# One field of the last tile fetched by single rows on SyncE, weights loaded from ScalarE's queue

**Trace summary.** The page is one execution under the profiler, slowest core; times in us unless marked ns, Lnnn a source line. Parts: engine busy times, 40 slices in busy tenths (PEclk is TensorE's granted clock), DMA queues, the critical chain, the costliest instruction groups (busy, mean ns, idle before and its releaser), DMA issues.

```text
span 106.6 us, 2528 instructions
## 1 busy us (share of the span) xinstructions
PE 100.8 (95%) x1015; PEld 71.1 (67%) x1019; DVE 73.5 (69%) x191; ACT 45.4 (43%) x109; POOL 62.6 (59%) x72
## 2 busy tenths in 40 slices
PE   4989999999999999999999999999899979998991
PEld 4834445454545444546996668999799959996790
DVE  5199999999999999999924950059705970069601
ACT  4280677260513321321708916099209951196020
POOL 2177777777777777777777777777777730000000
PEclk9999999999999999999999999999999999999999
DMA  1999968374745658992221122121121110000000
GB/s 27 227 325 402 366 238 263 87 188 158 232 128 129 228 144 235 368 331 75 62 55 51 49 52 55 49 75 52 51 55 49 52 49 6 0 6 0 0 0 1
DMA packets 6796, 13.12 MB, mean 123 GB/s; under 512 B 1904, under 2 KB 4080, under 8 KB 6784
## 3 DMA queue, kind: packets, MB, share of 16 engines
q1 hardware_dynamic: 4560, 8.56, 24.1%
q0 software_dynamic: 2080, 4.26, 14.9%
q10 hardware_dynamic: 144, 0.13, 1.0%
HBM read 12.95 MB, written 0.00 MB: 121 GB/s over the span
## 4 chain that ended last, share of the span: by engine, by line
POOL 56%; issue 19%; PE 11%; DMA 6%; ACT 4%; POOLq 1%; DVE 0%; DVEq 0%
POOL rows L237 56%; PE pZ L308 4%; DMA idx<-ids 4%; ACT zT L488 3%; PE pT L337 3%; DMA rows<-tbl,idx 2%; PE pG L354 2%; POOLq L81 1%; PE pH L354 1%; PE pG L345 1%; PE pH L327 0%; PE pG L327 0%; DVE h L468 0%; ACT h L516 0%; PE pT L251 0%
## 5 line engine op out<-in xcount | busy, mean ns | idle before, releaser
L237 POOL DMA_INDIRECT rows<-tbl,idx x65 | 61.8, 951 | 23.0 <-issue 19.5
L442 DVE TENSOR_SCALAR hot<-ids_all,row_s 128x512 bf16<-128x512 int16 x78 | 25.3, 393 | 2.3 <-DMA ids_all<-ids_small 2.3
L488 ACT ACTIVATE vec<-pZ 128x512 f32<-128x512 f32 (+1 forms) x8 | 10.4, 1304 | 28.4 <-PE pZ L285 28.4
L488 ACT ACTIVATE zT<-pZ 30x96 f32<-30x96 f32 x64 | 15.4, 241 | 16.3 <-PE pZ L308 15.5
L451 DVE COPY_PREDICATED zT<-take_s,pZ 32x96 f32<-32x96 int32 x16 | 4.2, 263 | 22.2 <-ACT zT L488 21.8
L308 PE MATMUL pZ<-vec 128*64 128x54 f32 x512 | 15.8, 223 | 0.3 <-DVE zT L456 0.3
L308 PEld LDWEIGHTS pZ<-vec 128*64 128x64 f32 x512 | 15.3, 138 | 1.1 <-ACT vec L488 0.7
L275 PE MATMUL pZ<-hot,raw 128*128 128x512 bf16 x61 | 15.0, 379 | 0.7 <-DVE hot L442 0.3
L280 PE MATMUL pZ<-hot,rest 128*128 128x512 bf16 x63 | 15.1, 379 | 0.1
L285 PE MATMUL pZ<-hot,low 128*128 128x512 bf16 x64 | 15.1, 379 | 0.0
L453 DVE COPY_PREDICATED zT<-take_s,pZ 30x96 f32<-30x96 int32 x48 | 12.5, 260 | 0.9
(11 more groups left out here) (53 smaller groups left out, 77.6 us busy)
## 6 DMA issues: line engine op xcount, KB each, us to landing
raw<-small SPq DMA_DIRECT2D x9, 512.0 KB, 4.1
ids_all<-ids_small SPq DMA_DIRECT2D x9, 128.0 KB, 4.6
rows<-tbl,idx POOLq DMA_INDIRECT x65, 3.2
w1z_s<-w1z SPq DMA_DIRECT2D x1, 768.0 KB, 6.6
w_s<-w SPq DMA_DIRECT2D x1, 512.0 KB, 7.3
raw<-small SPq DMA_DIRECT2D x1, 384.0 KB, 4.4
dnT<-dense SPq DMA_DIRECT2D x1, 256.0 KB, 6.0
w1d_s<-w1d SPq DMA_DIRECT2D x1, 256.0 KB, 5.4
```

What stands on the lines that cost most here:

```text
L237: pool.indirect_dma_start(rows[:, t, f, :], None, tables[f], bass.IndirectOffsetOnAxis(ap=idx[:, t, f:f + 1], axis=0)).then_inc(got[t][c], 16)
L442: dve.tensor_scalar(hot[:, n % RING, :], ids_all[:, o, :], row_s[:, k:k + 1], None, ALU.is_equal).then_inc(hot_done, 1)
L488: return act.activation(to, of, ACT.Copy)
```

**Old kernel.**

| what | value |
|---|---|
| median of 3 runs | 108.06 us |
| profiled execution, its own time | 108.36 us |
| profiled execution, span | 106.6 us |
| TensorE busy | 100.8 us (95%) |
| GpSimd gathers, 65 | 61.8 us, mean 951 ns |
| VectorE busy | 73.5 us (69%) |
| ScalarE busy | 45.4 us (43%) |
| granted TensorE clock | 1.0 in all slices |
| share of GpSimd's gathers in the chain that ended last | 56% |

**Computes.**

```python
# dense [512, 128]; ids [512, 26]; tables of 1000 to 125000 rows x 128 floats
e = stack([tbl_f[ids[:, f]] for f in range(26)], axis=1)
T = concatenate([dense[:, None, :], e], axis=1)          # 512 x 27 x 128
Z = einsum('bnd,bmd->bnm', T, T)[:, iu0, iu1]            # 351 products per sample
h = relu(concatenate([Z, dense], axis=1) @ W_top1 + b_top1)   # 479 -> 512
h = relu(h @ W_top2 + b_top2)                                 # 512 -> 256
y = h @ W_top3                                                # 256 -> 1
```

**Modification.** The last field of tile 3's fourth chunk is no longer gathered on GpSimd. SyncE loads its 128 ids into registers, 16 at a time, and issues one transfer of 512 bytes for each row: eight behind each table load from the fifth on, and the other 80 behind the last table. TensorE waits for all 128 before it transposes that chunk. The weights are issued from ScalarE's queue after the fifth and sixth picked table. The second activation of tile 2's first layer is placed ahead of the last quarter of tile 3's spread.

```diff
+OWN_FIELD = CHUNKS[NT - 1][3][-1]
+LOADED = 16
+STEP = 8
...
+            def load_ids(first):
+                _, at = nc.values_load_multi_w_load_instructions(
+                    own_idx[:, first:first + LOADED], engines=[mybir.EngineType.SP], min_val=0,
+                    max_val=tables[OWN_FIELD].shape[0] - 1,
...
+            def fetch(first, at):
+                for i, r in enumerate(at):
+                    sp.dma_start(rows[first + i:first + i + 1, NT - 1, OWN_FIELD, :],
+                                 tables[OWN_FIELD][bass.ds(r, 1), :]).then_inc(own_got, 16)
...
-            sp.dma_start(take_s[:, :], take).then_inc(take_in, 16)
-            sp.dma_start(w1d_s[:, :], w1d).then_inc(w1_in, 16)
-            sp.dma_start(w1z_s[:, :, :], w1z).then_inc(w1_in, 16)
+                if o == 2:
+                    sp.dma_start(own_idx[:, :], own_ids).then_inc(own_ids_in, 16)
+                if o == RAW:
+                    sp.wait_ge(own_ids_in, 16)
+                if o >= RAW:
+                    first = (o - RAW) * STEP
+                    if first % LOADED == 0:
+                        at = load_ids(first)
+                    fetch(first, at[first % LOADED:first % LOADED + STEP])
+            for first in range((NH - RAW) * STEP, P, LOADED):
+                fetch(first, load_ids(first))
...
                     for f in fields:
+                        if (t, f) == (NT - 1, OWN_FIELD):
+                            continue
                         pool.indirect_dma_start(
...
-                pe.wait_ge(got[t][c], 16 * len(CHUNKS[t][c]))
+                own = t == NT - 1 and OWN_FIELD in CHUNKS[t][c]
+                pe.wait_ge(got[t][c], 16 * (len(CHUNKS[t][c]) - own))
+                if own:
+                    pe.wait_ge(own_got, 16 * P)
...
+            def load(o):
+                if o == 4:
+                    act.dma_start(take_s[:, :], take).then_inc(take_in, 16)
+                    act.dma_start(w1d_s[:, :], w1d).then_inc(w1_in, 16)
+                    act.dma_start(w1z_s[:, :, :], w1z).then_inc(w1_in, 16)
+                if o == 5:
+                    ...
...
             relu1(2, 0)
+            relu1(2, 1)
             spread_even(3, range(Q - 1, Q))
-            relu1(2, 1)
```

More of the change, by code:

```diff
@@ L77, in fold, with build @@
     return odd, third, where
-def build(nc, ids, ids_small, take, dense, small, tables, w1z, w1d, w2, b2, w3, out):
+def build(nc, ids, own_ids, ids_small, take, dense, small, tables, w1z, w1d, w2, b2, w3, out):
     with ExitStack() as ctx:
@@ L89, in sem @@
             return ctx.enter_context(nc.semaphore(name))
+        own_idx = sb("own_idx", [1, P], I32)
         idx = sb("idx", [P, NT, NL + 1], I32)
@@ L140, in build @@
         ids_in = sem("ids_in")
+        own_ids_in = sem("own_ids_in")
+        own_got = sem("own_got")
         ids_all_in = [sem(f"ids_all_in{o}") for o in range(NH)]
@@ L201, in _ @@
         def _(sp):
+            def load_ids(first):
+                _, at = nc.values_load_multi_w_load_instructions(
+                    own_idx[:, first:first + LOADED], engines=[mybir.EngineType.SP], min_val=0,
+                    max_val=tables[OWN_FIELD].shape[0] - 1,
+                    skip_runtime_bounds_check_because="ids index this table in the reference")
+                return at
+            def fetch(first, at):
+                for i, r in enumerate(at):
+                    sp.dma_start(rows[first + i:first + i + 1, NT - 1, OWN_FIELD, :],
+                                 tables[OWN_FIELD][bass.ds(r, 1), :]).then_inc(own_got, 16)
             sp.dma_start(idx[:, :, :], ids).then_inc(ids_in, 16)
@@ L213, in _ @@
                     sp.dma_start(dnT[:, :], dense).then_inc(dense_in, 16)
-            sp.dma_start(take_s[:, :], take).then_inc(take_in, 16)
-            sp.dma_start(w1d_s[:, :], w1d).then_inc(w1_in, 16)
-            sp.dma_start(w1z_s[:, :, :], w1z).then_inc(w1_in, 16)
-            sp.dma_start(w2_s[:, :, :], w2.rearrange("(k p) n -> p k n", p=P)).then_inc(small_in, 16)
-            sp.dma_start(b2_s[:, :], b2.broadcast_to([P, N2])).then_inc(small_in, 16)
-            sp.dma_start(w3_s[:, :], w3.broadcast_to([P, N2])).then_inc(small_in, 16)
+                if o == 2:
[9 more added lines that the diff above has]
+                fetch(first, load_ids(first))
             sp.wait_ge(y_done, NT)
@@ L516, in relu1 @@
                 act.activation(h1[:, i * C1 // 2:(i + 1) * C1 // 2, :], pL[t][i], ACT.Relu).then_inc(act1, 1)
+            def load(o):
[4 more added lines that the diff above has]
+                if o == 5:
+                    act.dma_start(w2_s[:, :, :], w2.rearrange("(k p) n -> p k n", p=P)).then_inc(small_in, 16)
+                    act.dma_start(b2_s[:, :], b2.broadcast_to([P, N2])).then_inc(small_in, 16)
+                    act.dma_start(w3_s[:, :], w3.broadcast_to([P, N2])).then_inc(small_in, 16)
             act.dma_start(ids_all[:, 0:1, :],
@@ L544, in _ @@
                     keep(t, c)
+                load(o)
             act.wait_ge(picked_first, 1)
@@ L617 @@
         words[o, :filled] = x[f"tbl_{f}"]
+    ids = np.ascontiguousarray(x["ids"][:, gathered].reshape(P, NT, NL + 1)[paired])
     arrays = {
-        "ids": np.ascontiguousarray(x["ids"][:, gathered].reshape(P, NT, NL + 1)[paired]),
+        "ids": ids,
+        "own_ids": np.ascontiguousarray(ids[:, NT - 1, OWN_FIELD][None]),
         "ids_small": np.ascontiguousarray(
@@ L637 @@
     out = nc.dram_tensor("out", (B, 1), F32, kind="ExternalOutput").ap()
-    build(nc, ap["ids"], ap["ids_small"], ap["take"], ap["dense"], [ap["small"][o] for o in range(NH)],
+    build(nc, ap["ids"], ap["own_ids"], ap["ids_small"], ap["take"], ap["dense"], [ap["small"][o] for o in range(NH)],
           [ap[f"tbl_{f}"] for f in gathered], ap["w1z"], ap["w1d"],
```

**Forecast.** The prediction took GpSimd's gathers, 1.25 us apart, to bound the kernel where the change acts; one gather less, limited by ScalarE's copy, would start TensorE's last transpose 0.55 us sooner, giving 107.5 us, range 106.9 to 110.0.

**Effect.** The kernel needs nearly the same time, 0.41% more.

The changed kernel takes 108.44 us (median of 20 runs, 107.97 to 108.79) against 108.06 us of the kernel before on the same chip. The ratio is 1.0041, 95% interval 1.0029 to 1.0053: it is slower by 0.4%, where 107.5 us had been forecast. The profiled execution took 108.42 us with a span of 106.7 us.

The account below looks back on a forecast made before the run.

Parts of the forecast that it names:

- The step that failed: GpSimd's gathers, 1.25 us apart: with one gather less, the last lands 1.25 us earlier, near 86.6 us.
- the gain behind the gathers: TensorE's last transpose of tile 3, held by ScalarE's copy, starts at about 87.3 us, not 87.86: 0.55 us gained.
- the activation: Moving tile 2's activation gives nothing: the layer behind it waits for VectorE's last copy of tile 3, at 99.26 us.
- SyncE is in time: SyncE's rows end at 78 to 84 us, landing some 2 us more, just in time for about 86.6 us.
- The strongest fear: Register work spaces SyncE's rows 0.57 us apart, ending near 93 us; TensorE waits some 5 us, time about 113 us.

**Why the prediction was wrong.**

**The main cause.** The kernel was forecast to gain because GpSimd has one gather less; the gain was lost because GpSimd's gathers start later (the first at 5.55 us in place of 4.94) and the second one takes 1.73 us in place of 0.94. In the traces the fourth gather ends 1.43 us later than before (11.36 against 9.93 us), which is more than the 1.25 us of the gather that was taken away, so the last one starts at 85.52 us in place of 85.33. With all of the change but SyncE's 128 row transfers and what serves them, the last gather started at 84.03 us, and the kernel took 107.71 us in place of 108.44.

**Why the second gather is long.** In the traces of all eleven kernels, a gather that starts within the first table's two long subtractions on VectorE (about 1.2 us each) ends 0.81 to 0.82 us behind that subtraction, whether it started 0.29 or 1.09 us into it. Before, the second gather starts 0.25 us ahead of the first subtraction and takes 0.94 us. In the changed kernel it starts 0.29 us into it and takes 1.73 us, because the first gather starts 0.35 us behind VectorE's first operation and not 0.02 us ahead of it. When the second subtraction has ended, the changed kernel has three gathers in place of four: one gather, 1.24 us, is lost, as much as the change had saved. The other 0.19 us is that VectorE and TensorE are later too in the changed kernel's execution. That VectorE holds the gather is read from these times; no run moved its operations.

**What in SyncE's rows does it.** Neither loading the ids later (108.38 us, second gather 1.73 us) nor moving their buffer behind the others (108.33 us, 1.73 us) helped, and the load and the buffer alone, put into the kernel before, left it at 108.24 us, with a ratio of 1.0006 and a second gather of 0.95 us. The kernel with all 128 transfers at fixed addresses, which need no instructions between them, took 107.56 us with a second gather of 0.95 us. The same fixed transfers with two instructions ahead of each, which only test a semaphore that is already up, took 108.32 us with a second gather of 1.74 us. So the late start comes with the instructions that stand between SyncE's many transfers, register instructions and idle tests alike. The same tests behind all transfers left the second gather at 0.94 us (their 108.13 us, ratio 0.9988 with 0.9960 to 1.0017, decides nothing), and so did eight transfers with their register instructions. In the four kernels with the many instructions in between, the first gather starts 0.35 to 0.37 us behind VectorE's first operation and the second takes 1.73 to 1.74 us; in the other seven the first starts 0.00 to 0.03 us ahead of it, and the second takes 0.94 or 0.95 us. From the first gather's start to the last's it was 79.77 to 79.97 us in the four, and 79.13 to 79.14 us in the four others that have 64 gathers. None of the 44 runs of the four was shorter than 107.97 us; 32 of the 40 runs of those four others were.

Why the ids land later for GpSimd when SyncE's program holds instructions that run from 10.6 us on stays open. No load of instructions shows in any of the traces from 1 to 20 us, so that is not what can be seen to do it. The order in SyncE's program was shown to matter, by one trace of each kernel; why was not.

**What the gathers don't account for.** With a gather less and the early start, the chain that ended last holds no gather any more: it goes from the landing of the small tables' ids over ScalarE and TensorE. The time then follows TensorE. The seven transposes ahead of the last one started at 85.41 us in an execution of 107.27 us (fixed addresses), at 86.05 us in one of 107.90 us (no rows by SyncE) and at 86.31 us in one of 108.22 us (tests behind the transfers), and the last transpose 1.38 us behind them each time, held by ScalarE's copy. In the changed kernel they started at 86.29 us, so the last one could have started at about 87.67 us, an estimate from these 1.38 us; it started at 87.98. Of the 0.55 us between this and the 87.43 us without SyncE's rows, the gathers cost 0.31 us, then, and TensorE's own later start 0.24. With the ids loaded later the second gather took 1.73 us, and the last transpose still started at 87.69 us, as with the tests behind the transfers.

A gather lost and a gather saved leave the kernel where it was; they don't explain a median 0.38 us above it. Whether the change also makes the loads of the start land later, for TensorE too, was not shown. Nor was why the kernel before with 384 idle tests behind its loads took 108.65 us (ratio 1.0058, 1.0013 to 1.0103, from four runs) with a second gather of 0.94 us.

**The step that failed.** "One gather less lets the last one land 1.25 us earlier, near 86.6 us." This took the start of the gathers as untouched, since the change puts nothing of its own ahead of them but one small load. The last gather landed at 87.94 us (85.52 + 2.42), where it had landed at 87.82. The chain is a sum of a start and of 64 or 65 steps, and only the steps were counted, each at the same length; that a step can be longer by what VectorE does when it starts was not in it.

**What held: the gain behind the gathers.** It had been said that the last transpose would start at about 87.3 us, held by ScalarE's copy, and that 0.55 us would be gained of 1.25. Without SyncE's rows it started at 87.43 us, after 0.45 us of waiting for ScalarE, and tile 3's products started 0.41 us sooner, at 88.61 us. The median gained 0.38 us (107.71 against 108.09 us beside it; ratio 0.9974, interval 0.9946 to 1.0001, so not clear of noise). The mechanism was right and the size a little high. What was missing is that TensorE's chain then sets the time.

**What held: the activation.** Moving tile 2's activation was forecast to give nothing. The second layer of tile 2 waited 0.31 us for it before, and in the changed kernel it does not:

```profile
97.95 1.13 PE L354 MATMUL pH<-w_s,h 128*128 128x256 f32 x4 [0.31 <-ACT h L516]
```

```profile
96.69 1.95 PE L385 MATMUL pH<-w_s,h 128*128 128x256 f32 x8
```

But TensorE then waits 0.41 us for VectorE's last copy of tile 3, at 99.38 us (99.26 us before). The freed time turned into that wait.

**What held: SyncE is in time.** Its rows had been estimated to end at 78 to 84 us and to be needed at about 86.6 us. They ended at 81.57 us, and no transpose waited for them. Rows stood about 0.40 us apart, inside the 0.4 to 0.47 us assumed, and a load of 16 ids into registers took 1.16 to 1.24 us, where 1 us had been put in without a row to go by. The strongest fear, rows 0.57 us apart that end near 93 us and a wait of some 5 us, did not come about. (That sum left out the 2 us of landing; with them the wait for rows needed at 86.6 us would have been some 8 us, an estimate from its own terms.) The kernel became slower by another way, which the prediction did not have.

**Reading a gather's length.** The time that GpSimd shows for a gather is not the time to its data: the last one of the changed kernel took 0.94 us on the engine, and 2.42 us from its start to its landing. The Trainium skill, Perfetto Trace Analysis, section "DMA Instruction — SWDGE (GPSIMD)", states that the end shown for such a transfer is when its descriptors have been generated, not when the data has moved. These two numbers agree with that. So the 1.73 us of the second gather are not its data's way to SBUF; the third gather began 0.30 us behind them.

**What to carry to other kernels.**

When a chain is bound by one engine's equal steps, look at its start as well as at its pitch: a step saved at the end (1.25 us) is gone when the first steps are 1.43 us later. Compare the first few instructions of the bounding engine in both traces before blaming the new work, and see what the other engines execute at that moment: a gather that started 0.54 us later against VectorE met its subtraction and took 0.79 us longer. Here the new transfers cost nothing that could be measured; the late start came with the instructions between them. When one chain is shortened, look for the chain that takes over: here it was TensorE's. Work that is moved to an idle queue can act on others, so price it by a run with the new work left out, and by one with only its form changed.

**What the runs showed of the hardware that was not expected.**

- Two instructions ahead of each of SyncE's 128 single-row transfers, even idle ones, went with gathers that start 0.35 to 0.37 us behind VectorE's first operation, in place of 0.00 to 0.03 us ahead of it, and with a second gather of 1.73 to 1.74 us in place of 0.94 to 0.95. That gather had ended 2 us or more before the first of those transfers was issued (8.66 against 10.73 us with idle tests, 8.85 against 11.99 us in the changed kernel).
- A gather on GpSimd that started within one of VectorE's first two subtractions ended 0.81 to 0.82 us behind it in all eleven traces. That made gathers of 0.94 us last 0.95 to 1.03 us where they started near its end, and 1.73 us where one started 0.29 us into it.
- A register-addressed row needed this on SyncE (the view of the changed kernel's line 220; operation, count, duration in ns as least, median and largest, then first and last start in us), besides the loads of ids:

```profile
L220 SPq FUSED_REGOPS  x128: 37/37/46, 11.8 to 81.2; - x128
L220 SPq MOVE rows<-tbl x128: 29/29/29, 11.9 to 81.3; - x128
L220 SPq DMA_DIRECT2D rows<-tbl x128: 224/225/303, 12.0 to 81.3; - x128
```

  Eight such rows took 3.16 to 3.62 us, about 0.4 us each, and the last 88 with five loads of 16 ids took 43.02 us; eight at fixed addresses took 2.31 to 2.36 us.
- The start of the gathers differs between executions that have the same short second gather: the first one started at 4.26 us in one profile (execution of 107.27 us) and at 5.16 us in another (108.22 us), and TensorE's late transposes moved with it (85.41 and 86.31 us). Such kernels spread over 0.7 to 1.3 us from run to run, more than the 0.55 us that was forecast as the gain.
